# The first batch's routing moved into the tail of the preceding cross-attention of a fused four-layer decoder

**Trace summary.** How to read it: one execution, slowest core, us unless ns; L and a number is a source line. 1 busy time by engine, 2 the same in 40 slices (tenths; PEclk the granted TensorE clock), 3 DMA queues, 4 the chain that set the end, 5 groups by cost and what they waited for, 6 DMA issues and landing times. The chain is left out here.

```text
span 1394.0 us, 22585 instructions
## 1 busy us (share of the span) xinstructions
PE 1247.8 (90%) x7350; PEld 865.4 (62%) x7350; DVE 864.6 (62%) x1997; ACT 701.8 (50%) x1902; POOL 636.7 (46%) x733
## 2 busy tenths in 40 slices
PE   7997999999999999969999995999989851999995
PEld 5884467457547646748855883444434321999994
DVE  6884767776786776648746884667766330344444
ACT  4553467457547646737645672254545430444440
POOL 5651744772682597343311220002755764455550
PEclk9996999999999999979999996999999985999997
DMA  9950000000000000000000002000111002678857
GB/s 350 409 242 0 1 1 1 1 0 2 1 1 1 1 1 4 7 1 1 1 7 4 2 1 102 0 0 18 65 42 51 25 23 83 208 277 294 299 207 277
DMA packets 57107, 105.12 MB, mean 75 GB/s; under 512 B 20302, under 2 KB 38962, under 8 KB 56352
## 3 DMA queue, kind: packets, MB, share of 16 engines
q1 hardware_dynamic: 45984, 89.46, 17.6%
q0 software_dynamic: 8704, 13.17, 2.8%
q10 hardware_dynamic: 2304, 1.05, 0.3%
HBM read 72.52 MB, written 35.23 MB: 77 GB/s over the span
## 5 line engine op out<-in xcount | busy, mean ns | idle before, releaser
L1954 PE MATMUL moh_banks<-sb_moh_wp,moh_x_t 128*128 128x512 f32 x480 | 222.0, 605 | 4.5 <-ACT wide_space L2036 4.0
L2209 DVE TENSOR_TENSOR wide_space<-moh_banks,moh_gated 128x1024 f32<-128x1024 f32 x96 | 116.9, 1218 | 58.3 <-PE moh_banks L1954 46.2
L1954 PEld LDWEIGHTS moh_banks<-sb_moh_wp,moh_x_t 128*128 128x128 f32 x480 | 87.4, 192 | 98.2 <-issue 83.9
L1509 POOL DMA_INDIRECT buffers<-mx_rows,mx_slot_u x128 | 126.2, 986 | 41.6 <-issue 41.6
L1715 DVE TENSOR_TENSOR ex_hid<-ex_ps,ex_sil 128x480 f32<-128x480 f32 x64 | 42.1, 658 | 132.7 <-PE ex_ps L1635 111.1
L2036 ACT ACTIVATE wide_space<-moh_banks,moh_gated 128x64 f32<-128x64 f32 x384 | 83.6, 328 | 67.3 <-PE moh_banks L1954 41.6
L2199 DVE TENSOR_REDUCE moh_ntop<-moh_banks 128x1 f32<-128x512 f32 x120 | 77.1, 684 | 64.1 <-PE moh_banks L1892 63.8
L2261 POOL TENSOR_TENSOR moh_half<-moh_spread 128x640 f32<-128x640 f32 x32 | 50.3, 1584 | 134.3 <-DVE moh_spread L2191 134.3
L2045 ACT ACTIVATE moh_probs<-moh_banks,moh_ntop 128x512 f32<-128x512 f32 x120 | 81.6, 687 | 47.8 <-DVE moh_ntop L2199 47.8
L1264 ACT ACTIVATE mx_act_out<-mx_ps_g 128x512 f32<-128x512 f32 x80 | 47.8, 597 | 107.9 <-PE mx_ps_g L1140 104.1
L1746 POOL DMA_INDIRECT chosen<-ex_out,ex_rows x80 | 79.1, 988 | 31.5 <-POOL ex_pad_p L1744 18.9
(11 more groups left out here) (356 smaller groups left out, 2885.6 us busy)
## 6 DMA issues: line engine op xcount, KB each, us to landing
sb_moh_wp<-in_l_experts SPq DMA_DIRECT2D x48, 576.0 KB, 6.2
ex_w<-in_l_experts SPq DMA_DIRECT2D x16, 576.0 KB, 7.1
chosen<-zero_rows SPq DMA_DIRECT2D x16, 512.0 KB, 14.2
buffers<-no_tokens SPq DMA_DIRECT2D x10, 772.0 KB, 22.8
ex_rows<-buffers SPq DMA_DIRECT2D x16, 482.5 KB, 3.8
sb_moh_wp<-chosen SPq DMA_DIRECT2D x14, 512.0 KB, 8.6
sb_moh_wp<-in_moh_wp SPq DMA_DIRECT2D x1, 3840.0 KB, 19.3
l0x_v_bd<-in_l0x_v SPq DMA_DIRECT2D x4, 720.0 KB, 9.9
```

Of the source, the lines that this page charges most:

```text
L1509: nc.gpsimd.indirect_dma_start(g.buffers[:, :], bass.IndirectOffsetOnAxis(ap=slot_u[:, s, j, k:k + 1], axis=0), rows[:, s, j, k, :], None, ...
L1954: nc.tensor.matmul(banks[:, e, :], x_t[:, b % 2, j, :], w["moh_wp"][:, kind * ME + e, :], start=True, stop=True).then_inc(projected, 1)
L2209: nc.vector.tensor_tensor(prod[:, s, e:e + width, :].rearrange("p e (h d) -> p e h d", h=MH), banks[:, e:e + width, :].rearrange("p e (h d ...
```

**Old kernel.**

- time, median of 3 runs: 1395.05 us (1390.77 to 1396.63)
- the profiled execution's own time: 1395.83 us
- its span in the trace: 1394.0 us
- TensorE (PE) busy: 1247.8 us (90%)
- TensorE weight loads (PEld) busy: 865.4 us (62%)
- VectorE (DVE) busy: 864.6 us (62%)
- ScalarE (ACT) busy: 701.8 us (50%)
- GpSimd (POOL) busy: 636.7 us (46%)
- mean granted TensorE clock: 0.947 of full speed

**Reference program.**

```python
def _L2_ffn_ref(hidden_states, router_weight, e_score_bias, gate_up_proj, down_proj, shared_gate_w, shared_up_w, shared_down_w):
    ...
    shared_out = jax.nn.silu(x @ shared_gate_w.T) * (x @ shared_up_w.T) @ shared_down_w.T
    xf = x.astype(jnp.float32)
    router_logits = xf @ router_weight.T
    routing_weights = jax.nn.softmax(router_logits, axis=-1)
    corrected = routing_weights + e_score_bias
    _, top_idx = jax.lax.top_k(corrected, TOP_K)            # 6 of 32 experts
    top_w = jnp.take_along_axis(routing_weights, top_idx, axis=-1)
    top_w = top_w / jnp.clip(top_w.sum(axis=-1, keepdims=True), NORM_MIN)
    ...
    gu = jnp.einsum('th,eih->tei', x, gate_up_proj)
    gate, up = jnp.split(gu, 2, axis=-1)
    hmid = jax.nn.silu(gate) * up
    y = jnp.einsum('tei,ehi->teh', hmid, down_proj)
    out = jnp.einsum('teh,te->th', y, combine) + shared_out
...
x = x + jnp.tanh(g_xattn[2]) * _L2_xattn_ref(_layernorm(x, axis=-1), ctx_1024, ctx_1024, ...)
x = x + jnp.tanh(g_ffn[2]) * _L2_ffn_ref(_layernorm(x, axis=-1), ...)
```

**Patch.** The routing's helpers and semaphores move out of the mixture stage into a function of their own, `router`, whose buffers lie in `wide_space`, the room of the second cross-attention's keys. For batch 0 the normalisation, the transposes and the copy `x_t` now stand between steps 15 and 16 of the third cross-attention, the logits and the maximum between steps 16 and 17, and the exponentials and the division of the softmax behind step 17. What follows (the six best, the weights, the split) stays at the head of the mixture stage on VectorE. On TensorE and ScalarE the units now begin at once: the transposes of the weights (`turn_weights`) and their copy (`keep_weights`) stand behind the gate and up products and the silu of unit 1.

```diff
+            for k in range(1, TILES):
                 second.pe(pe, k, k % 2)
+            routes.turn_next(pe, 0, spare)
+            second.pe(pe, TILES, TILES % 2)
+            pe.wait_ge(g.loaded["moe"], g.count["moe"])
+            routes.route_logits(pe, 0, spare)
+            second.pe(pe, TILES + 1, (TILES + 1) % 2)
...
+            for k in range(-1, TILES):
                 second.act(act, k, k % 2)
+            routes.keep_next(act, 0, spare)
+            second.act(act, TILES, TILES % 2)
+            second.act(act, TILES + 1, (TILES + 1) % 2)
+            routes.exponentials(act, 0)
...
+            for k in range(2, TILES):
                 second.dve(dve, k, k % 2)
+            dve.wait_ge(second.rstd_made, TPB)
+            routes.normalise(dve, 0)
+            second.dve(dve, TILES, TILES % 2)
+            routes.route(dve, 0, 2, spare)
+            second.dve(dve, TILES + 1, (TILES + 1) % 2)
+            for i in range(3, LATER):
+                routes.route(dve, 0, i, spare)
...
+def router(nc, g, ctx, room):
...
+    CHAIN = 14 + 2 * TPB
+    SOFT_1, SOFT_2, BEST, WEIGHTS, SPLIT = 2, 3, (4, 6), (7, 8, 12), 14
...
+    xn = place([P, TPB, D])
+    x_t = place([P, 2, SEQ])
...
+    def turn_next(pe, b, side):
+        pe.wait_ge(xn_made, (b + 1) * TPB)
+        after(pe, comb_kept, b)
+        for j in range(TPB):
+            last = nc.tensor.transpose(side[:, j * P:(j + 1) * P], xn[:, j, :], g.ident)
+        last.then_inc(x_moved, 1)
+
+    def route_logits(pe, b, side):
+        pe.wait_ge(x_kept, b + 1)
+        for j in range(TPB):
+            last = nc.tensor.matmul(side[:, j * E:(j + 1) * E], x_t[:, b % 2, j * P:(j + 1) * P], w["moe_router"],
+                                    start=True, stop=True)
+        last.then_inc(logits, 1)
+
+    def turn_weights(pe, b, side):
+        pe.wait_ge(split_made, (b + 1) * 3)
+        flat = split[:, :, :, :].rearrange("p j k e -> p j (k e)")
+        for j in range(TPB):
+            last = nc.tensor.transpose(side[0:3 * E, 0:PAD // 2].bitcast(BF16)[:, j * P:(j + 1) * P], flat[:, j, :], g.ident_bf)
+        last.then_inc(comb_moved, 1)
+
+    def keep_next(act, b, side):
+        act.wait_ge(x_moved, b + 1)
+        after(act, logits, b - 1)
+        nc.scalar.copy(x_t[:, b % 2, :], side[:, :]).then_inc(x_kept, 1)
+
+    def exponentials(act, b):
+        act.wait_ge(chain, b * CHAIN + 2)
+        nc.scalar.activation(soft[:, :, :], soft[:, :, :], ACT.Exp).then_inc(exped, 1)
+
+    def keep_weights(act, b, side):
+        act.wait_ge(comb_moved, b + 1)
+        nc.scalar.copy(comb_t[:, b % 2, :], side[0:3 * E, 0:PAD // 2].bitcast(BF16)).then_inc(comb_kept, 1)
+
+    def normalise(dve, b):
+        after(dve, x_moved, b)
+        for j in range(TPB):
+            t = b * TPB + j
+            nc.vector.tensor_scalar(xn[:, j, :], g.x[:, t, :], g.norm[:, t, 0:1], g.norm[:, t, 1:2],
+                                    ALU.subtract, ALU.mult).then_inc(xn_made, 1)
...
+    def route_softmax(dve, b, part, side):
+        if part == 0:
+            done[0] = 0
+            dve.wait_ge(logits, b + 1)
+            lg = side[:, 0:TPB * E].rearrange("p (j e) -> p j e", j=TPB)
+            link(dve, b, nc.vector.tensor_reduce(tops[:, :], lg, AX.X, ALU.max))
+            link(dve, b, nc.vector.tensor_tensor(soft[:, :, :], lg, tops[:, :, None].to_broadcast(wide), ALU.subtract))
+        else:
+            dve.wait_ge(exped, b + 1)
+            link(dve, b, nc.vector.tensor_reduce(tops[:, :], soft[:, :, :], AX.X, ALU.add))
+            link(dve, b, nc.vector.reciprocal(tops[:, :], tops[:, :]))
+            link(dve, b, nc.vector.tensor_tensor(soft[:, :, :], soft[:, :, :], tops[:, :, None].to_broadcast(wide), ALU.mult))
+            link(dve, b, nc.vector.tensor_tensor(score[:, :, :], soft[:, :, :], w["moe_bias"][:, None, :].to_broadcast(wide), ALU.add))
...
+    def route(dve, b, i, side):
+        if i in (SOFT_1, SOFT_2):
+            route_softmax(dve, b, i - SOFT_1, side)
+        elif i in BEST:
+            route_best(dve, b, 2 * BEST.index(i))
+            route_best(dve, b, 2 * BEST.index(i) + 1)
+        elif i in WEIGHTS:
+            route_weights(dve, b, WEIGHTS.index(i))
+        elif i == SPLIT:
+            route_split(dve, b)
...
-            turn_next(0)
-            route_logits(0)
-            turn_weights(0)
...
+                        if k == 1:
+                            first.turn_weights(pe, 0, side)
                         if u == 0:
                             pe.wait_ge(comb_kept, b + 1)
                         after(pe, hidden_made, b * PAIRS + u)
...
-            keep_next(0)
-            exponentials(0)
-            keep_weights(0)
...
+                    if k == 1:
+                        first.keep_weights(act, 0, side)
...
-            normalise(0)
-            for i in range(N):
-                route(0, i)
+            for i in range(LATER, N):
+                first.route(dve, 0, i, side)
...
+LATER = 4
...
-            middle(nc, g, (gate(1), gate(5), gate(2)), laid, made[1], w1, w2, keys, values)
-        mixture_and_last_layer(nc, g, gate(6), gate(3), gate(7))
+            routes = router(nc, g, ctx, wide_space)
+            middle(nc, g, (gate(1), gate(5), gate(2)), laid, made[1], w1, w2, keys, values, routes)
+            mixture_and_last_layer(nc, g, gate(6), gate(3), gate(7), routes)
```

More of the change, by code:

```diff
@@ L664, in halved_attention, with middle @@
     return own
-def middle(nc, g, gates, laid1, made2, w1, w2, keys, values):
+def middle(nc, g, gates, laid1, made2, w1, w2, keys, values, routes):
     N = F1U
@@ L777, in _ @@
             pe.wait_ge(x_added, BATCH)
-            for k in range(1, TILES + 2):
+            for k in range(1, TILES):
                 second.pe(pe, k, k % 2)
+            routes.turn_next(pe, 0, spare)
[3 more added lines that the diff above has]
+            second.pe(pe, TILES + 1, (TILES + 1) % 2)
         @block.scalar
@@ L815, in _ @@
             keep_delta(BATCH - 1)
-            for k in range(-1, TILES + 2):
+            for k in range(-1, TILES):
                 second.act(act, k, k % 2)
+            routes.keep_next(act, 0, spare)
+            second.act(act, TILES, TILES % 2)
+            second.act(act, TILES + 1, (TILES + 1) % 2)
+            routes.exponentials(act, 0)
         @block.vector
@@ L867, in _ @@
             second.centre_of(dve, TILES - TPB, TILES)
-            for k in range(2, TILES + 2):
+            for k in range(2, TILES):
                 second.dve(dve, k, k % 2)
+            dve.wait_ge(second.rstd_made, TPB)
[5 more added lines that the diff above has]
+                routes.route(dve, 0, i, spare)
         @block.sync
@@ L899, in _, with place, link, route_best @@
             pool.wait_ge(second.rstd_made, TILES)
-def mixture_and_last_layer(nc, g, gate, ctx_gate, last_gate):
+def router(nc, g, ctx, room):
+    E = E2
+    CHAIN = 14 + 2 * TPB
+    SOFT_1, SOFT_2, BEST, WEIGHTS, SPLIT = 2, 3, (4, 6), (7, 8, 12), 14
+    w = g.w
+    own = Core()
+    used = [0]
+    def place(shape, dt=F32):
+        n = 1
+        for size in shape[1:]:
+            n *= size
+        words = n * (2 if dt is BF16 else 4) // 4
+        at = room[0:shape[0], used[0]:used[0] + words]
+        used[0] += words
+        at = at if dt is F32 else at.bitcast(dt)
+        names = "abcd"[:len(shape) - 1]
+        if len(names) == 1:
+            return at
+        return at.rearrange("p (" + " ".join(names) + ") -> p " + " ".join(names), **dict(zip(names[1:], shape[2:])))
+    xn = place([P, TPB, D])
+    x_t = place([P, 2, SEQ])
+    soft = place([P, TPB, E])
+    score = place([P, TPB, E])
+    rest = place([P, TPB, E])
+    hit = place([P, TPB, E, K2])
+    best = place([P, TPB, 8])
+    best_at = place([P, TPB, 8], U32)
+    best_f = place([P, TPB, 8])
+    tops = place([P, TPB])
+    pad = place([P, 1])
+    split = place([P, TPB, 3, E], BF16)
+    comb_t = place([3 * E, 2, SEQ], BF16)
+    xn_made, x_moved, x_kept, logits, chain, exped, split_made, rest_made, comb_moved, comb_kept = (
+        ctx.enter_context(nc.semaphore("route_" + n)) for n in
+        "xn_made x_moved x_kept logits chain exped split_made rest_made comb_moved comb_kept".split())
+    own.x_t, own.comb_t, own.x_moved, own.x_kept, own.comb_kept, own.SOFT_1 = x_t, comb_t, x_moved, x_kept, comb_kept, SOFT_1
+    done = [0]
+    def turn_next(pe, b, side):
[26 more added lines that the diff above has]
+        nc.scalar.copy(comb_t[:, b % 2, :], side[0:3 * E, 0:PAD // 2].bitcast(BF16)).then_inc(comb_kept, 1)
+    def link(dve, b, op):
+        done[0] += 1
+        op.then_inc(chain, 1)
+        dve.wait_ge(chain, b * CHAIN + done[0])
+    def normalise(dve, b):
[4 more added lines that the diff above has]
+                                    ALU.subtract, ALU.mult).then_inc(xn_made, 1)
+    wide = [P, TPB, E]
+    def route_softmax(dve, b, part, side):
[11 more added lines that the diff above has]
```

(91 more changed lines are left out.)

**Effect.** The kernel now needs 0.61% less time.

| | before | the change |
|---|---|---|
| time, median | 1394.33 us (1390.77 to 1396.63, 9 runs) | 1384.74 us (1383.52 to 1389.01, 9 runs) |
| ratio to before, 95% interval | | 0.9939 (0.9926 to 0.9952) |
| second comparison, median | 1394.06 us (1390.75 to 1398.91, 11 runs) | 1387.93 us (1384.64 to 1389.66, 8 runs) |
| its ratio to before, 95% interval | | 0.9954 (0.9936 to 0.9972) |
| span of the shown trace | 1394.0 us | 1386.6 us |

The account below looks back on a forecast made before the run. One serial chain of three engines was taken to bound the kernel between the two stages; 12.2 us saved at the head less 2.4 to 3.3 us added to the tail left about 9 us: 1386.3 us, range 1382.0 to 1391.0.

Parts of the forecast that it names:

- a serial chain of three engines: Head of the mixture stage: VectorE, TensorE and ScalarE hand on the first batch's routing from 848.35 to 868.93 us.
- The head in 8.4 us: Mixture stage's start to the first spread of the routing weights: 8.4 us instead of 20.6, so 12.2 us saved.
- the products of units 0 and 1 just fit: Head: the gate and up products, at half clock at first, run within VectorE's 7.1 us from six best to split.
- The tail longer by 2.4 to 3.3 us: Attention's last steps: normalising, transposes, logits and the rest of the softmax, moved there, add 2.4 to 3.3 us.
- The strongest way to slower: Pauses ahead of steps 16 and 17 drop TensorE's clock to half; slower overall was given 0.05.
- Its worse form: Half clock through the last two steps and first units to about 880 us: some 15 us, giving about 1401 us.

**Why the prediction was right about the time and wrong about the tail.**

The main cause of the gain: the head of the mixture stage, from VectorE's first instruction to the first spread of the routing weights (the product `ps_c` of unit 1), fell from 20.58 to 8.29 us (12.3 us), and the tail of the attention, from the end of step 15's products of weights and values to that first instruction, grew by 5.2 us (2.8 in the most favourable of three traces). The sum, 7.1 to 9.5 us, agrees within the intervals with the measured 8.5 us (ratio 0.9939, 0.9926 to 0.9952) and with the 6.4 us of a second comparison (0.9954, 0.9936 to 0.9972). The forecast was 1386.3 us; the medians were 1384.74 and 1387.93. That the first came out 1.6 us below the forecast, although the tail cost more than forecast, is scatter: the execution whose trace shows a tail longer by 5.2 us took 1388.34.

- **That a serial chain of three engines bounds the head, and that its end moves the end of the kernel:** right. Behind the first spread the traces of the two kernels take 525.07 and 525.29 us.
- **The head in 8.4 us** (7.1 us of VectorE from the six best to the split, 1.3 us for the transposes and the copy): right, 8.29 us in each of three traces. The forecast that the products of units 0 and 1 just fit beside it was right too: the last ended at 858.68, and TensorE then waited 1.53 us for the split.
- **Both parts are needed.** With the products alone put ahead of the weights, and all the routing back at the head, the head took 15.49 us and the kernel 1390.62 (ratio 0.9972). With the routing alone moved, it took 12.64 us and the kernel 1391.69 (0.9980), since the tail's 5.3 us ate most of it.
- **The tail longer by 2.4 to 3.3 us:** this step failed. The sum added 1.7 us for normalising and transposing ahead of step 16, 0.3 to 1.1 us for the logits and 0.4 us for the rest of the softmax. It allowed for half clock in the logits alone (their low end is 0.2 by the rows, half of 1.91 less 0.77) and held the products of step 16 at full clock. Behind TensorE's 1.70 us of waiting the clock fell to 1.2 GHz: the 20 products of step 16 took 4.51 us instead of 2.43 and the logits 1.89, and the tail grew by 5.2 us. With the routing alone moved, behind the same wait, they took 4.50. Filling that wait with transposes that nothing reads, with all else as in the change, kept the 20 products at 2.43 us and the logits at 1.06, with a tail only 1.5 us longer than before; with the normalisation made earlier, so that the wait for it was gone, they took 2.43 and 1.06 as well. So at full clock the terms were too large. Step 16 began 1.4 us later than before (2.19 us behind step 15's end instead of 0.77). The logits and the rest of the softmax added 0.2 us (the tail with the normalisation made earlier, 10.97 us against 10.73), or 0.1 with the wait filled, where step 17's last two products also ran faster than before (0.49 us, not 0.79). The clock's fall, which the sum left out but for the logits, cost 1.4 to 3.8 us on top (tails of 13.55 to 15.97 us in three traces of the change, less 12.20 with the wait filled).
- **The strongest way to slower,** that the clock falls to half in the attention's last steps, named what the sum left out. It put a fall in the tail alone at about 5 us, to give 1391 us, and was right in kind: the fall came in every trace of the change, at 1.4 to 3.8 us. Its worse form, half clock up to 880 us, did not come: the unit products ran at full clock from about 857.7.

The Trainium skill, "TensorE: Matmul & The Clock Gate", section "What's actually happening", says that "the default state is throttled, and activity releases the throttle". The filled wait agrees (2.43 against 4.51 us). The same section of the Trainium skill says that the number of slow matmuls at a kernel's start differs between runs of one and the same kernel. The three traces of the change show such a difference in the middle of a kernel (4.51, 4.51 and 3.05 us).

What stays open: whether the times gain from holding the clock. With the normalisation made earlier, tail and head were 5.0 us shorter than in the change's trace, yet the kernel took 1385.23 us (ratio 0.9932, 0.9911 to 0.9953, 4 runs). In its trace 1.6 of the 5.0 us went again behind the head, where the clock fell behind a wait of 2.00 us that every trace has. It fell there in three of eight traces, with the tail's clock held (this one) and not held (a trace of the change, and the one with the routing alone moved); why in these is not shown. The executions also differ by up to 6 us before they come to the tail, and four runs do not resolve the rest. Each variant was traced once, and so was the head of the kernel before; its tail of 10.73 us came again (10.74) where the products alone were put ahead.

**What to carry to other kernels.**

A serial chain at a stage's head is worth shortening from both ends: begin what needs early data in the tail of the stage before, and put work that does not need its result beside what is left; here the two parts gave 3.9 and 2.8 us alone, and 8.5 and 6.4 together in two comparisons. Price the tail with the clock in mind: a new wait of 1.7 us behind 17 us in which TensorE was busy for 16.9 cost about 1.5 us by itself and 1.4 to 3.8 us by the clock behind it, and making its input a few steps earlier took the wait away. Where a saving is smaller than the scatter of executions, cut both traces at shared instructions and compare the stretches, those behind the change too.

**What the runs showed of the hardware that was not expected.**

The granted clock fell behind a wait of 1.70 us in the middle of dense work, and stayed at 1.2 GHz in a stretch of 6 us in which TensorE was busy throughout (clock 0.50); in another execution of the same program the same 20 products took 3.05 us instead of 4.51. A longer wait did less: behind one of 2.00 us, later in the same program, TensorE's products kept full clock in five of eight traces (1.02 us for a unit's two gate products) and fell to half in three (1.91 us for two gate or up products).

The load of silu's table took 1.28 us and cost next to nothing in either kernel. In the change it lies beside TensorE's first gate product of 2.05 us. In the kernel before it ended at 865.33, 0.11 us behind the gate product that the silu waited for as well (863.20 to 865.22).
